# Attention maxima four groups ahead instead of five, and VectorE's small operations of a head in one row

**Profiler page.** How to read it: one execution, slowest core, us unless ns; L and a number is a source line. 1 busy time by engine, 2 the same in 40 slices (tenths; PEclk the granted TensorE clock), 3 DMA queues, 4 the chain that set the end, 5 groups by cost and what they waited for, 6 DMA issues and landing times.

```text
span 710.6 us, 15013 instructions
## 1 busy us (share of the span) xinstructions
PE 651.3 (92%) x5873; PEld 447.2 (63%) x5873; DVE 518.4 (73%) x1036; ACT 413.9 (58%) x784; POOL 56.5 (8%) x99
## 2 busy tenths in 40 slices
PE   4999998999999999985878999999999858599997
PEld 3888886755555555544656555555555434489997
DVE  4565653979999999714548799999998064668784
ACT  3333334168888888851311788888888614346663
POOL 3000000001000100100000000100100330300000
PEclk9999999579999999996977799999999979699999
DMA  6385678513243237491000223323420100205430
GB/s 214 124 290 178 231 220 269 95 45 79 58 91 76 60 90 160 123 238 24 0 1 0 46 54 83 90 48 89 91 46 2 67 23 1 89 0 166 160 118 16
DMA packets 40023, 68.55 MB, mean 96 GB/s; under 512 B 12176, under 2 KB 23064, under 8 KB 36888
## 3 DMA queue, kind: packets, MB, share of 16 engines
q1 hardware_dynamic: 39960, 67.68, 34.4%
HBM read 50.50 MB, written 17.04 MB: 95 GB/s over the span
## 4 chain that ended last, share of the span: by engine, by line
PE 85%; DVE 8%; DMA 3%; ACT 2%; issue 1%; SPq 1%; DVEq 0%
PE psum L1244 83%; DVE mx L956 2%; PE psum L1263 1%; DMA k_parts<-arena 1%; DMA pbuf<-in_ctx 1%; DVE pbuf L1075 1%; PE psum L1295 1%; DMA kst<-k_parts 1%; DVE x L1033 0%; DVE rs L863 0%; DVE stats L845 0%; DVE rs L854 0%; ACT pbuf L664 0%; DVE rs L1130 0%; DVE w_rows L1185 0%
## 5 line engine op out<-in xcount | busy, mean ns | idle before, releaser
L956 DVE TENSOR_REDUCE mx<-psum 128x1 f32<-128x512 f32 x512 | 317.9, 683 | 24.2 <-PE psum L1244 20.7
L664 ACT ACTIVATE pbuf<-psum 128x512 f32<-128x512 f32 x512 | 274.7, 603 | 55.2 <-PE psum L1244 43.6
L1244 PE MATMUL psum<-kst,qst 50*128 50x256 f32 x1024 | 208.5, 326 | 2.7 <-DVE mx L956 1.9
L1244 PEld LDWEIGHTS psum<-qst,kst 50*128 50x128 f32 x1024 | 139.7, 192 | 94.5 <-ACT pbuf L664 80.6
L1244 PE MATMUL psum<-qst,kst 50*128 50x256 f32 x1024 | 197.8, 316 | 0.9 <-ACT pbuf L664 0.5
L1244 PE MATMUL psum<-pbuf,vst 128*17 128x256 f32 x2048 | 163.4, 393 | 0.0
L1244 PEld LDWEIGHTS psum<-kst,qst 50*128 50x128 f32 x1024 | 148.5, 199 | 9.0 <-DVE mx L956 4.3
L1244 PEld LDWEIGHTS psum<-pbuf,vst 128*17 128x17 f32 x2048 | 34.5, 96 | 35.4 <-issue 1.8
L643 ACT ACTIVATE arena<-psum,zero_col 128x512 fp32r<-128x512 f32 x16 | 11.0, 689 | 46.7 <-PE psum L1244 46.7
L557 POOL COPY vst<-values 128x512 f32<-128x512 f32 x32 | 19.6, 613 | 233.5 <-PE psum L1244 127.7
L564 POOL CAST qst<-qst 2x256 fp32r<-2x256 f32 x32 | 12.7, 396 | 279.9 <-ACT qst L673 279.9
(11 more groups left out here) (193 smaller groups left out, 899.0 us busy)
## 6 DMA issues: line engine op xcount, KB each, us to landing
k_parts<-arena SPq DMA_DIRECT2D x16, 1024.0 KB, 4.6
kst<-k_parts SPq DMA_DIRECT2D x64, 256.0 KB, 4.5
kst<-k_parts SPq DMA_DIRECT2D x64, 128.0 KB, 4.5
pbuf<-in_ctx SPq DMA_DIRECT2D x8, 512.0 KB, 4.4
expert_raw<-in_L_ffn_gate_w SPq DMA_DIRECT2D x4, 512.0 KB, 3.9
expert_raw<-in_L_ffn_up_w SPq DMA_DIRECT2D x4, 512.0 KB, 4.8
expert_raw<-in_L_ffn_down_w SPq DMA_DIRECT2D x4, 512.0 KB, 5.7
pbuf<-in_L_ffn_gate_w SPq DMA_DIRECT2D x4, 512.0 KB, 3.7
```

Source lines behind the costliest of these rows:

```text
L664: nc.scalar.activation(pbuf[:, g % NBUF, n % 2 * BANK:(n % 2 + 1) * BANK], score_bank(g0, n), ACT.Exp, scale=SCALE).then_inc(probs, 1)
L956: nc.vector.tensor_reduce(mx[:, u % 2, k:k + 1], max_bank(g0, k), AX.X, ALU.max).then_inc(max_part, 1)
L1244: return nc.tensor.matmul(o, lhsT, rhs, start=start, stop=stop, **k)
```

**Starting point.**

| what | value |
|---|---|
| median of 3 runs | 711.56 us (711.25 to 713.9) |
| profiled execution, its own time | 712.31 us |
| profiled execution, span | 710.6 us |
| PE busy | 651.3 us (92%) |
| DVE (VectorE) busy | 518.4 us (73%) |
| ACT (ScalarE) busy | 413.9 us (58%) |
| DVE `mx` reductions, L956 | x512, 317.9 us, 683 ns each |
| ACT exponentials, L664 | x512, 274.7 us, 603 ns each |
| chain that ended last, by engine | PE 85%, DVE 8%, DMA 3%, ACT 2% |
| PE, 217 to 234 us (inside the first attention) | 17.00 us busy, clock 1.00 |
| DVE, 217 to 234 us | 16.36 us busy |
| ACT, 217 to 234 us | 14.32 us busy |

**Computes.**

```python
def cross_attention(query, ctx, Wq, Wk, Wv, Wo, bo):      # layer 1 adds biases bq, bk, bv
    q = (query @ Wq).reshape(1, 256, 16, 16).transpose(0, 2, 1, 3)
    k = (ctx @ Wk).reshape(1, 4096, 16, 16).transpose(0, 2, 1, 3)
    v = (ctx @ Wv).reshape(1, 4096, 16, 16).transpose(0, 2, 1, 3)
    attn = softmax(einsum('bhqd,bhkd->bhqk', q, k) * 16 ** -0.5, axis=-1)
    o = einsum('bhqk,bhkd->bhqd', attn, v).transpose(0, 2, 1, 3).reshape(1, 256, 256)
    return o @ Wo + bo

x = x + cross_attention(layernorm(x), ctx_1024, ...)      # once in each layer
```

**Patch.**

`AHEAD` goes from 10 to 8. The scores' last eight steps, not ten, carry the maxima of the head behind the next, and the first eight, not six, carry the last ones of the next head. TensorE's places for `shift` and `total` stay. On VectorE the reduction that stood between the reciprocal and the cast moves behind the subtraction, so row maximum, reciprocal, cast, product and subtraction stand directly behind each other. The attention starts with 8 maxima of head 1 ahead of the first score instead of 10. The work is the same in number and size.

```diff
-AHEAD = 10
+AHEAD = 8
 ...
                     row_max(g0 + 1, u + 1)
                     if not first:
                         invert_sums(g0 - 1, u + 1)
-                if left >= 2:
-                    head_max(g0 + 2, u, 0)
-                if left >= 1:
                     max_first_part(g0 + 1, u + 1)
                     if not first:
                         normalise(g0 - 1, u + 1, head - 1)
                     max_second_part(g0 + 1, u + 1)
                 if left >= 2:
-                    for k in (1, 2):
-                        head_max(g0 + 2, u, k)
-                if left >= 2:
-                    for k in range(3, AHEAD):
+                    for k in range(AHEAD):
                         head_max(g0 + 2, u, k)
```

**Outcome.** About level: a run takes 0.46% more time than it did.

The kernel after took 714.04 us (median of 19 runs, 708.37 to 716.67) against 710.22 us for the kernel before beside it (19 runs, 708.07 to 713.9). The ratio is 1.0046, with a 95% interval from 1.0028 to 1.0063: about 0.0046 x 711 = 3.3 us, 2 to 4.5 us. Over its 19 runs the median of the kernel before is 1.3 us lower than over those 3, so that much of the distance to the forecast is not the change's.

The account below looks back on a forecast made before the run. TensorE was taken to set the pace in the attention loops, with VectorE nearly as full. Stalls of +10.4 and +1.6 us against -2.4 us summed to +9.6 us, less a little for coupling: 720.5 us, range 714.5 to 723.5 us.

Parts of the forecast that it names:

- The slack is used up and TensorE stalls in each head: Attention heads: the last reduction, two score steps later, uses up the split maxima's 0.59 us slack before TensorE's shift load.
- 0.37 us of stall in each head, +10.4 us: Shift in each of 28 heads: TensorE loads at 257.49 instead of 257.10, about 0.37 us of stall, +10.4 us.
- 0.8 us more in the first head of each layer, +1.6 us: First head of each layer: no sum product lets VectorE catch up, so a larger stall, 0.8 us, +1.6 us in all.
- The attentions start two reductions earlier, -2.4 us in all: Start of each layer's scores, where VectorE alone paces: two reductions earlier, 4 x 0.60 = -2.4 us.
- ScalarE's later wait moves along and absorbs nothing: ScalarE's copy of the shift waits behind the shift, so its later wait moves along and doesn't absorb the stall.

**Why the prediction had the right side and too large a size.**

The main cause of the loss is a new wait on TensorE. It must hold back the shift of the next head (the matmuls that bring its split row maxima into `qst`) until VectorE has split them, because the last two maxima of the head now come behind `total` (the product with the summed values of the head before). The distance from one head to the next grew from 10.725 to 10.90 us: 0.175 us in each of 28 heads, 4.9 us. With `total` put behind those two maxima, and nothing else changed, the distance went back to 10.727 us and the kernel took 710.22 us, where the kernel before took 711.79 us beside it (ratio 0.9967, interval 0.9934 to 0.9999).

Point by point:

- *The slack is used up and TensorE stalls in each head: right.* TensorE's weight loads stand idle for 0.50 us ahead of the shift's in the kernel after, until the split maxima come. The chain from the row maximum to the subtraction took the 0.41 us that was read off the start of the attention, and the signal behind it 0.05 us.
- *0.37 us of stall in each head, +10.4 us: twice too large, and this is the step that failed.* The slack of the split maxima was put at 0.59 us. It was measured to the start of the shift's weight load, at 257.10 us, as if TensorE were free there. But that load ran under the mix (the product of exponentials and values just ahead of the shift); the matmuls it served started at 257.31 us, 0.21 us later. So delaying the load cost nothing until it reached that point. Of the 0.39 us by which the load moves against the mix, 0.21 us is hidden and 0.18 us is lost. When the load would start was forecast rightly, 0.62 us behind the mix; what that delay costs was not. The matmul row stood right beside the load's row. The Trainium skill ("TensorE: Matmul & The Clock Gate", "Step-by-step: what each phase is for") says that PE pulls weight loads ahead of matmuls in flight. The trace agrees: the load starts 0.21 us ahead of its matmuls in the kernel before, and together with them in the kernel after, where it had waited for its operand.
- *0.8 us more in the first head of each layer, +1.6 us: wrong, it is none.* The 0.8 us were an estimate without a row behind it. In the first head TensorE has a granted clock of 0.50, its lower level, and a step group takes 2.13 us instead of 1.22 us. So VectorE is the one that waits. In the kernel after the split maxima of that head were ready at 143.82 + 0.17 = 143.99 us, and the shift's matmuls came at 145.34 us, 1.35 us later.
- *The attentions start two reductions earlier, -2.4 us in all: right.* From the first row maximum to ScalarE's first exponential it took 139.08 - 132.58 = 6.50 us before and 135.12 - 129.82 = 5.30 us after in the first attention, and 6.56 and 5.37 us in the second: 1.20 and 1.19 us less, where 2 x 0.60 was forecast. Behind that point the clock's return lies over it: in the second attention it is 24.66 us before and 22.55 us after from the first row maximum to the first `total`, -2.11 us, but there the granted clock also came back earlier (0.82 from 395 to 400 us, where the kernel before still had 0.50). That moment scatters, below.
- *ScalarE's later wait moves along and absorbs nothing: right as a sum.* From the mix ahead of the shift to the next mix it took 1.33 us before and 1.66 us after, 0.33 us more; the step group behind that took 1.49 and 1.35 us, 0.14 us less. Part of a wait came one group sooner, and the two together are 0.19 us longer, the size of the stall.

The last shift of each attention waits longer than the others. In the first attention of the kernel after:

```profile
296.83 0.63 PE L1238 MATMUL psum<-pbuf,vst 128*17 128x256 f32 x8
...
297.82 0.62 PE L1238 MATMUL psum<-pbuf,vst 128*17 128x256 f32 x8
298.68 0.28 PE L1238 MATMUL psum<-neg_ident,m 128*2 128x128 bf16 x4 [0.24 <-DVE m L976]
```

The shift starts 298.68 - 297.82 = 0.86 us behind the start of the mix; before it was 299.93 - 299.49 = 0.44 us, so 0.42 us is lost. The step group ahead of it carries no maxima of a further head, since there is none, and takes TensorE 297.82 - 296.83 = 0.99 us instead of the 1.22 us of the other heads; TensorE is there sooner and waits longer. This explains that from the 14th `total` of an attention to its last it took 16.06 us before and 16.51 us after, 0.45 us more. With `total` put behind the last two maxima this shift, too, started 0.45 us behind the mix.

The sum with the measured terms is 28 x 0.175 + 2 x (0.42 - 0.175) - 2.4 = +3.0 us, inside the measured 2 to 4.5 us.

That the two halves of the change belong together was also measured. With the maxima four groups ahead but a reduction still between the small operations, the kernel took 730.61 us (2 runs; ratio 1.0253 to the 711.79 us of the kernel before beside it, interval 1.0189 to 1.0316). With the maxima five groups ahead and the small operations in one row it took 710.56 us (ratio 0.9978, interval 0.995 to 1.0005), so the row alone costs nothing that these runs show.

**What to carry to other kernels.**

When a result comes later, its cost counts from where the consumer would really have started: on TensorE that was here the matmul's row, not the row of its weight load, which lay under the work before it. A distance of pipeline stages is not free even if both engines have room: look at what the producing engine waits for just ahead of the last item of a batch. If a long step of another kind stands there (here `total`, 252.56 - 252.01 = 0.55 us until the next scores), try to move that step behind the item; here this got back the whole stall with one changed line.

**What the runs showed of the hardware.**

The granted TensorE clock falls to its lower level at the start of each attention, and how long it stays there differs between traces. In the kernel before it was 0.94 from 120 to 125 us, where PE was busy for 3.80 of 5 us, and 0.50 from 125 to 150 us. It comes back at no fixed place of the work. The windows of three traces in the second attention (stretch, length, PE busy, clock, DMA share, GB/s). The kernel before:

```profile
395.00:400.00 5.00, 5.00 (x41) 0.50 0.01 3
400.00:405.00 5.00, 4.99 (x62) 0.91 0.09 20
```

The kernel with the row of small operations alone:

```profile
400.00:405.00 5.00, 5.00 (x44) 0.50 0.01 2
405.00:410.00 5.00, 5.00 (x56) 0.80 0.75 159
```

The kernel with `total` put later:

```profile
390.00:395.00 5.00, 5.00 (x48) 0.61 0.01 3
395.00:400.00 5.00, 5.00 (x72) 1.00 0.23 66
```

The first two have the same first row maximum within 0.2 us (384.05 and 383.88 us) and the same TensorE order, and yet the first reciprocal of a head's sum comes 25.42 us behind it in one and 27.85 us in the other. That 2.4 us is as large as a term of this forecast. It is one reason to read a change of this size from the period of a head, which repeats within 0.03 us, and not from one trace's span.
